# Attention scores in three single PSUM banks, row maxima in two pairs of their own, in a four-layer conditioned kernel

## The chip, the cores and the metric

The kernel runs on one core of a Trainium2 chip. The metric is device microseconds of one execution, start to end. Five engines of the core work side by side, each through its own list of instructions in order, and they wait for each other on semaphores only: TensorE (PE: matmuls and transposes, into PSUM), ScalarE (ACT), VectorE (DVE), GpSimd (POOL) and SyncE (SP, which here issues DMAs). PSUM is written here as eight banks of 128 partitions by 512 float32 each, numbered 0 to 7.

## The reference

Four layers follow each other on `x` of 8 batches by 512 tokens by 256 channels, each conditioned on a vector of 64 numbers for each batch: a transformer block, a gated feed-forward layer with quantized activations, a low-rank adapter whose weights come from the condition, and a layer norm. The change touches the attention of the first layer:

```python
def _attention(x, W_q, W_k, W_v, W_o):
    b, l, dm = x.shape
    d_head = dm // N_HEADS                       # 16 heads of 16 channels
    scale = sqrt(N_HEADS / dm)                   # 0.25
    q = split(x @ W_q.T)
    k = split(x @ W_k.T)
    v = split(x @ W_v.T)
    attn = jax.nn.softmax(scale * jnp.einsum('bnqd,bnkd->bnqk', q, k), axis=-1)
    o = jnp.einsum('bnqk,bnkd->bnqd', attn, v)
    o = o.transpose(0, 2, 1, 3).reshape(b, l, dm)
    return o @ W_o.T
...
x = x + a_alpha * _attention(_ada_rmsnorm(x, t, attn_gamma_w, attn_beta_w), W_q, W_k, W_v, W_o)
x = x + f_alpha * _swiglu(_ada_rmsnorm(x, t, ffn_gamma_w, ffn_beta_w), gate_w, hidden_w, out_w, out_b)
```

The second layer's last part matters too, because it overlaps the next batch's attention: each tile of 128 tokens is quantized with its own scale, turned, and multiplied with a ternary weight (`hq @ wq.T`).

## The kernel before

All engines run the same order of stages, written out by hand in `batch_order`: each stage is a generator for each engine, and `take(flow, n)` advances it by n pieces. The eight batches follow each other. In every batch come attention, its output projection, the feed-forward part (`swiglu`), then `geglu` with its four tiles t of 128 tokens; the next batch's norm, Q, K and V are fitted in between.

**Attention** has 16 steps for a batch. Step = 4 g + kc: a group g of four heads (two pairs) and a block kc of 128 keys. On PE a step has the following pieces.

- `scores(step, i)`, L628: for pair i of the group, two matmuls, one for each head of the pair. The two heads lie in the upper and the lower 64 rows of the array (`tile_position=(HALF * e, 0)`), so they run side by side, and each fills one bank of 512 queries. ACT then turns both banks with one `Exp` of 128x1024 into `PR` (L990).
- `products(step - 1)`, L640: four heads side by side in 32 columns each multiply `PR` with `VA` (V with ones beside it) and add up in bank 3 over the four key blocks. It comes one step late.
- `maxima(b, pair, t, k)`, L598: scores the other way round (queries on partitions) for two heads into two banks, and DVE reduces them to negated row maxima (L1255). They serve later steps: the maxima of groups 2 and 3 are made during steps 0 to 7 (`some` is true there), two units a step, those of groups 0 and 1 (`maxima_lead`) in the batch before.
- Small insertions: `rows_turned` (L587) turns the maxima into rows in steps 5 and 9 (ACT copies them out at L969, and SP stores them into the operand `QS`); `group_turned` (L650) turns the summed output of the previous group in steps 6, 10 and 14 (DVE divides it at L1277 and L1280). In steps 8 to 15 the next batch's norm turns its tiles (L526).

In the names of the order listings below, `QS`, `KS` are the stacked query and key operands, `OA` a group's output, `NMp` the maxima, `Q_1` and `QT_1` the quantized last tile and its turned form, `H` the normed input.

**Banks.** `attention_banks()` gives three pairs of banks (0, 4 and 6, each with the bank after it) in turn to whatever comes next: in steps 0 to 7 scores, unit, scores, unit, and in steps 8 to 15 scores, scores. `bank(k)` lets PE wait until the last reader of bank k has finished. Bank 3 holds the products; bank 2 takes all turns.

**Last tile.** The last tile of `geglu` of batch b - 1 lies in the first steps of batch b: step 0, then `turn(3)` (L774, after ACT has quantized it at L1054 and L1057), step 1, then `down(3)` (L783). `PR` shares its memory with that tile's buffers, so the exponentials of steps 0 and 1 wait for its stages: with `q_made` for the first, and with `down_done` for the second of a step. DVE finishes the tile at L1356.

Of the kernel before, what the change touches and what calls it, by code (L numbers as in the profile page):

```python
# [14 lines left out]
P = 128  # L15
# [5 lines left out]
TT = T // P  # L21
# [13 lines left out]
ROWS_AT = {5: 2, 9: 3}  # L35
# [73 lines left out]

BANKS = attention_banks()  # L110


# [108 lines left out]
def cond_seq(nc, x, cond_t, vec_t, row_t, wqk_t, wv_t, wo_t, wg_t, wh_t, wout_t, out_b, wup_t, wdown_t,  # L221
             hyper, wd_t, bdd_t, wu_t, bdu_t, bd, bu, lin_b, ln_w, ln_b, out):
    with ExitStack() as ctx:
# [194 lines left out]
        exped = signal("exped", pairs(HEADS, GP))  # L418
# [69 lines left out]
        def tensor(pe):  # L488
# [49 lines left out]
            def norm(b, kind, th):  # L538
                return turned(b, kind, th, (2, 2) if kind == "A" else (2 * th, 2 * th + 1))
# [76 lines left out]
            def attention(b):  # L616

                def scores(step, i):
                    g, kc = divmod(step, G)
                    pair, k = GP * g + i, BANKS[step][0][i]  # L620
                    if kc == 0 and i == 0:
# [3 lines left out]
                    bank(k + 1)  # L625
# [29 lines left out]
                for step in steps:  # L655
                    g, kc = divmod(step, G)
                    some = BANKS[step][1]
# [19 lines left out]
                group_turned(NG - 1, 6)  # L677
# [86 lines left out]
            def geglu(b):  # L764

                def turn(t):
                    k = 2 if t == TT - 1 else 4
# [10 lines left out]
                def down(t):  # L778
                    k = 2 if t == TT - 1 else 5
# [120 lines left out]
        def scalar(act):  # L900
# [80 lines left out]
            def attention(b):  # L981
                def exps(step, i):
                    if i == 0 and step >= 2:
                        act.wait_ge(*mixed.at(b, step - 2))
                    if step < 2 and b:
                        t = TT - 2 + step
                        act.wait_ge(*(q_made.at(b - 1, t) if i == 0 else down_done.at(b - 1, t)))
                    k = BANKS[step][0][i]
                    act.wait_ge(*scored.at(b, (step, 2 * i + 1)))
                    act.activation(PR[:, step % 2, 2 * i:2 * i + 2, :], psum[:, k:k + 2, :], ACT.Exp,  # L990
                                   scale=SOFTMAX_SCALE).then_inc(*exped.up(b, (step, i)))

                for step in steps:
                    exps(step, 0)
                    exps(step, 1)
# [3 lines left out]
                    if step in ROWS_AT:  # L999
                        rows_made_(b, ROWS_AT[step], 2)  # L1000
# [36 lines left out]
            def geglu(b):  # L1037

                def turn(t):
                    if t >= 2:  # L1040
# [3 lines left out]
                                   psum[:, 2 if t == TT - 1 else 4, :].bitcast(BF16),  # L1044
# [88 lines left out]
        def vector(dve):  # L1133
# [27 lines left out]
            def norm(b, kind, th):  # L1161
# [27 lines left out]
                def scaled(dst, c):  # L1189
                    g = vecs[:, gamma * KC + c, b:b + 1]  # L1190
                    bias = None if beta is None else vecs[:, beta * KC + c, b:b + 1]
                    src = psum[:, 2, 2 * P * c:2 * P * (c + 1)] if kind == "A" else psum[:, 2 * th + c, 0:2 * P]
# [73 lines left out]
            def attention(b):  # L1266
# [17 lines left out]
                for step in steps:  # L1284
                    g, kc = divmod(step, G)
                    some = BANKS[step][1]
                    if some:
                        maxima(b, *next(later), some[0])
                    if kc == 2 and g:
                        group_norm(g - 1, 2)  # L1290
                    if some:
                        maxima(b, *next(later), some[1])
# [5 lines left out]
                group_norm(NG - 1, 6)  # L1298
# [53 lines left out]
            def geglu(b):  # L1352

                def finish(t):
                    dve.wait_ge(*down_done.at(b, t))
                    dve.scalar_tensor_tensor(out=X1[:, t, :], in0=psum[:, 2 if t == TT - 1 else 5, 0:D], scalar=quant[:, t % 2, 2:3],  # L1356
# [137 lines left out]
        def gpsimd(pool):  # L1494
# [82 lines left out]
            def attention(b):  # L1577
                for step in steps:
                    if step + 1 in ROWS_AT:
                        parts(b, ROWS_AT[step + 1])  # L1580
# [52 lines left out]
        def sync(sp):  # L1633
# [86 lines left out]
            def attention(b):  # L1720
                for step in steps:
                    if step in ROWS_AT:
                        rows_stored_(b, ROWS_AT[step])
# [142 lines left out]
```

## Time and profile before

| what | value |
|---|---|
| median of 3 runs | 1412.5 us (1411.77 to 1425.95) |
| profiled execution | 1416.79 us, of which the span is 1415.0 us |
| busy share of the span: PE, DVE, ACT, POOL | 80%, 63%, 45%, 12% |
| instructions | 17939 |

The profiled execution lies 0.3% over the median. A busy share is an average over all stages. Attention is one stage of several in each of eight batches, so what counts for it is which wait ends last inside it.

### The profile page before, as it was taken

How to read it: one execution, taken by the hardware profiler on the slowest of the kernel's cores; microseconds unless marked ns; L12 is line 12 of the kernel's file. 1: busy time of each engine (PE TensorE's matmuls, PEld its weight loads, DVE VectorE, ACT ScalarE, POOL GpSimd, SP SyncE). 2: the span in 40 equal slices, each digit the busy share in tenths (PEclk: the TensorE clock that was granted, in tenths of full speed). 3: DMA queues.
4: the chain of work that ended last, by engine and by line, in shares of the span. 5: the costliest groups of instructions: out<-in, count | busy, mean ns of one | idle time of the engine just before them, and what ended most of it. 6: DMA issues, size and time to landing. Idle time of an engine off the chain costs nothing.

```text
span 1415.0 us, 17939 instructions
## 1 busy us (share of the span) xinstructions
PE 1134.1 (80%) x6538; PEld 738.6 (52%) x6538; DVE 892.4 (63%) x1535; ACT 637.8 (45%) x841; POOL 164.7 (12%) x233
## 2 busy tenths in 40 slices
PE   5348899789978988889888997898889988786552
PEld 4113666357634765376635663476437652674441
DVE  3565576566756675667666676667656764444897
ACT  1327225652466236732565246624663367334220
POOL 1610100010000100010001000100001000100455
PEclk9559999899999998999999999999999999997765
DMA  3940414121420432141323042134304221012421
GB/s 85 261 123 2 92 35 77 72 59 34 109 74 24 69 87 55 42 91 35 77 72 76 17 108 74 30 63 97 85 3 92 61 59 50 17 34 71 148 65 61
DMA packets 57845, 98.56 MB, mean 70 GB/s; under 512 B 9208, under 2 KB 27928, under 8 KB 57504
## 3 DMA queue, kind: packets, MB, share of 16 engines
q1 hardware_dynamic: 56000, 90.08, 25.8%
q0 software_dynamic: 1760, 7.34, 1.8%
q8 instruction: 54, 0.88, 0.3%
q14 instruction: 31, 0.25, 0.1%
HBM read 69.51 MB, written 27.30 MB: 68 GB/s over the span
## 4 chain that ended last, share of the span: by engine, by line
PE 57%; DVE 21%; ACT 8%; DMA 7%; issue 4%; SPq 2%; POOL 0%; POOLq 0%; ACTq 0%; DVEq 0%
PE psum L640 8%; PE psum L741 8%; PE psum L798 7%; PE psum L718 6%; PE psum L598 6%; DVE NM L1255 5%; DMA qk_parts<-QT 5%; PE psum L749 4%; PE psum L628 4%; ACT PR L990 4%; PE psum L804 3%; PE psum L526 2%; PE psum L558 2%; PE psum L783 2%; DVE y L1470 2%
## 5 line engine op out<-in xcount | busy, mean ns | idle before, releaser
L1255 DVE TENSOR_REDUCE NM<-psum 128x2 f32<-128x1024 f32 x256 | 306.9, 1219 | 149.5 <-PE psum L598 149.5
L990 ACT ACTIVATE PR<-psum 128x1024 f32<-128x1024 f32 x256 | 251.4, 1024 | 111.0 <-PE psum L628 87.7
L598 PE MATMUL psum<-KS,QS 48*128 48x512 f32 x512 | 132.2, 513 | 38.2 <-DMA KS<-qk_parts 19.4
L640 PE MATMUL psum<-PR,VA 128*32 128x512 f32 x1024 | 145.5, 642 | 6.6 <-ACT PR L990 6.1
L628 PE MATMUL psum<-QS,KS 50*128 50x512 f32 x512 | 112.0, 469 | 47.1 <-DVE NM L1255 40.3
L598 PEld LDWEIGHTS psum<-KS,QS 48*128 48x128 f32 x512 | 54.2, 203 | 124.3 <-issue 41.1
L1024 ACT ACTIVATE SG<-psum 128x512 f32<-128x512 f32 x64 | 38.1, 595 | 160.8 <-PE psum L749 160.8
L798 PE MATMUL psum<-WUP_high,Hh 128*128 128x512 f32 x256 | 109.3, 427 | 0.0
L798 PE MATMUL psum<-WUP_low,Hh 128*128 128x512 f32 x256 | 103.5, 404 | 0.0
L628 PEld LDWEIGHTS psum<-QS,KS 50*128 50x128 f32 x512 | 49.9, 198 | 98.1 <-DVE NM L1255 66.0
L1561 POOL CAST NMp<-NM 128x16 fp32r<-128x16 f32 x32 | 10.5, 329 | 724.5 <-DVE NM L1255 724.5
L1366 DVE TENSOR_TENSOR HV<-HV,psum 128x512 f32<-128x512 f32 x64 | 43.9, 686 | 77.4 <-ACT HV L1069 77.4
L718 PE MATMUL psum<-WOUT_high,PPh 128*128 128x256 f32 x256 | 78.5, 306 | 0.4 <-DVE PPl L1331 0.4
L1331 DVE TENSOR_TENSOR PPl<-PP,PPh 128x512 fp32r<-128x512 f32 x64 | 44.3, 692 | 47.6 <-ACT PPh L1028 47.6
L1328 DVE TENSOR_TENSOR PP<-SG,psum 128x512 f32<-128x512 f32 x64 | 44.0, 688 | 46.9 <-ACT SG L1024 44.8
L526 PE MATMUL psum<-ident,H 128*128 128x128 f32 x192 | 34.6, 308 | 48.4 <-DVE H L1183 40.0
L718 PE MATMUL psum<-WOUT_high,PPl 128*128 128x256 f32 x256 | 72.7, 284 | 0.0
L718 PE MATMUL psum<-WOUT_low,PPh 128*128 128x256 f32 x256 | 72.6, 284 | 0.0
L804 PE MATMUL psum<-WUP_high,Hl 128*128 128x512 f32 x256 | 69.8, 395 | 0.0
L1069 ACT ACTIVATE HV<-psum 128x512 f32<-128x512 f32 x64 | 37.7, 590 | 62.6 <-PE psum L804 62.6
L1028 ACT ACTIVATE PPh<-PP 128x512 fp32r<-128x512 f32 x64 | 40.4, 632 | 51.5 <-DVE PP L1328 51.5
L798 PEld LDWEIGHTS psum<-WUP_high,Hh 128*128 128x128 f32 x256 | 50.0, 195 | 16.4 <-issue 5.1
(191 smaller groups left out, 2337.3 us busy)
## 6 DMA issues: line engine op xcount, KB each, us to landing
qk_parts<-QT SPq DMA_DIRECT2D x32, 512.0 KB, 5.0
HW<-in_hyper SPq DMA_DIRECT2D x32, 512.0 KB, 3.8
QS<-qk_parts SPq DMA_DIRECT2D x96, 128.0 KB, 4.3
KS<-qk_parts SPq DMA_DIRECT2D x96, 128.0 KB, 4.1
XA<-in_x SPq DMA_DIRECT2D x8, 512.0 KB, 5.1
X<-in_x SPq DMA_DIRECT2D x8, 512.0 KB, 4.1
mid<-X SPq DMA_DIRECT2D x8, 512.0 KB, 2.7
x<-mid SPq DMA_DIRECT2D x8, 512.0 KB, 5.5
```

What stands on the lines that cost most here:

```text
L526: tr = pe.transpose(psum[:, banks[c], at + t2 * P:at + (t2 + 1) * P], XN[:, t, c * P:(c + 1) * P], ident[:, :])
L598: pe.matmul(psum[:, k + e, :], QS[rows, pair, t * P:(t + 1) * P], KS[rows, pair, :], start=True, stop=True, tile_position=(HALF * e, 0)).t ...
L628: pe.matmul(psum[:, k + e, :], KS[rows, pair, kc * P:(kc + 1) * P], QS[rows, pair, :], start=True, stop=True, tile_position=(HALF * e, 0)) ...
L640: mm = pe.matmul(psum[32 * j:32 * j + 32, 3, :], VA[:, kc, G * g + j, :], PR[:, kc % 2, j, :], start=kc == 0, stop=kc == TT - 1, tile_posi ...
L718: mm = pe.matmul(psum[:, bk, (t % 2) * D:(t % 2 + 1) * D], h[:, f % 2, t * P:(t + 1) * P], w[:, f, :], start=f == 0 and k == 0 and t % 2 == 0,
L741: pe.matmul(psum[:, bk, tok], w[:, kc, cols], Gh[:, kc, tok], start=kc == 0 and w is wh, stop=False)
L749: mm = pe.matmul(psum[:, bk, tok], wh[:, kc, cols], Gl[:, kc, tok], start=False, stop=kc == KC - 1)
L798: pe.matmul(psum[:, bk, :], Hh[:, kc, tok], w[:, kc, cols], start=kc == 0 and w is WUPh, stop=False)
L804: mm = pe.matmul(psum[:, bk, :], Hl[:, kc, tok], WUPh[:, kc, cols], start=False, stop=kc == KC - 1)
L990: act.activation(PR[:, step % 2, 2 * i:2 * i + 2, :], psum[:, k:k + 2, :], ACT.Exp, scale=SOFTMAX_SCALE).then_inc(*exped.up(b, (step, i)))
L1255: dve.tensor_reduce(NM[:, g, t, 2 * i:2 * i + 2], psum[:, k:k + 2, :], AX.X, ALU.max, negate=True).then_inc(*max_reduced.up(b, (pair, t)))
L1331: dve.tensor_tensor(PPl[:, i, :], PP[:, i, :], PPh[:, i, :].bitcast(F32), ALU.subtract).then_inc(*pp_low.up(b, f))
```

## The change

Scores now go one head to a bank: 16 steps of four single matmuls and four exponentials of 128x512, with banks 6, 7 and 2 in turn. The maxima get two pairs of banks for themselves, 0 with 1 and 4 with 5. On PE a step becomes two scores, a unit, the third score, the products of the step before, the fourth score, the insertions, the second unit. The insertions of steps 0, 1, 5 and 6 take the next bank in the scores' turn (`BETWEEN`): the last tile's turn (bank 7) and its product (bank 6), the rows in step 5 (bank 2), the group in step 6 (bank 7). The later ones use banks 4 and 5, which the maxima have left by then, and the norm of the next batch uses bank 0 in place of 2. The waits of the exponentials of steps 0 and 1 on the last tile are split accordingly.

```diff
 def attention_banks():
-    ring = itertools.cycle((0, 4, 6))
+    ring = itertools.cycle((6, 7, 2))
     table = []
     for step in range(HEADS):
-        some = step < HEADS - LEAD
-        score0, unit0 = next(ring), next(ring) if some else None
-        score1, unit1 = next(ring), next(ring) if some else None
-        table.append(((score0, score1), (unit0, unit1) if some else ()))
+        scores = tuple(next(ring) for _ in range(G))
+        table.append((scores, next(ring) if step in BETWEEN else None))
     return table
...
+BETWEEN = (0, 1, 5, 6)
 BANKS = attention_banks()
+MAXIMA_BANKS = (0, 4)
+TURN_BANK, DOWN_BANK = BANKS[0][1], BANKS[1][1]
+GROUP_BANK = (BANKS[6][1], 4, 4, 5)
+ROWS_AT = {5: (2, BANKS[5][1]), 9: (3, 5)}
...
-                    for e in range(2):
-                        rows = slice(HALF * e, HALF * e + STACK + 2)
-                        pe.matmul(psum[:, k + e, :], KS[rows, pair, kc * P:(kc + 1) * P], QS[rows, pair, :], start=True,
-                                  stop=True, tile_position=(HALF * e, 0)).then_inc(*scored.up(b, (step, 2 * i + e)))
-                    free[k] = free[k + 1] = exped.at(b, (step, i))
+                    rows = slice(HALF * e, HALF * e + STACK + 2)
+                    pe.matmul(psum[:, k, :], KS[rows, pair, kc * P:(kc + 1) * P], QS[rows, pair, :], start=True,
+                              stop=True, tile_position=(HALF * e, 0)).then_inc(*scored.up(b, (step, j)))
+                    free[k] = exped.at(b, (step, j))
...
-                    pe.wait_ge(*exped.at(b, (step, GP - 1)))
+                    pe.wait_ge(*exped.at(b, (step, G - 1)))
...
                     scores(step, 0)
+                    scores(step, 1)
                     if some:
-                        maxima(b, *next(later), some[0])
-                    scores(step, 1)
+                        maxima(b, *next(later), MAXIMA_BANKS[0])
+                    scores(step, 2)
                     if step:
                         products(step - 1)
+                    scores(step, 3)
                     if kc == 2 and g:
-                        group_turned(g - 1, 2)
+                        group_turned(g - 1, GROUP_BANK[g - 1])
                     if step in ROWS_AT:
-                        rows_turned(b, ROWS_AT[step], 2)
+                        rows_turned(b, *ROWS_AT[step])
                     if some:
-                        maxima(b, *next(later), some[1])
+                        maxima(b, *next(later), MAXIMA_BANKS[1])
...
-                    k = BANKS[step][0][i]
-                    act.wait_ge(*scored.at(b, (step, 2 * i + 1)))
-                    act.activation(PR[:, step % 2, 2 * i:2 * i + 2, :], psum[:, k:k + 2, :], ACT.Exp,
-                                   scale=SOFTMAX_SCALE).then_inc(*exped.up(b, (step, i)))
+                        if j == 0:
+                            act.wait_ge(*q_made.at(b - 1, t))
+                        elif j == 2:
+                            act.wait_ge(*q_turned.at(b - 1, t))
+                        elif j == 3:
+                            act.wait_ge(*down_done.at(b - 1, t))
+                    act.wait_ge(*scored.at(b, (step, j)))
+                    act.activation(PR[:, step % 2, j, :], psum[:, BANKS[step][0][j], :], ACT.Exp,
+                                   scale=SOFTMAX_SCALE).then_inc(*exped.up(b, (step, j)))
```

Three places of PE's list show what moves. The first is one step of the first half of a batch (steps 2 to 4), before: scores are L628, units L598, products L640.

```order
L628 MATMUL psum<-QS,KS 128x512 x2
L598 MATMUL psum<-KS,QS 128x512 x2
L628 MATMUL psum<-QS,KS 128x512 x2
L640 MATMUL psum<-PR,VA 32x512 x4
L598 MATMUL psum<-KS,QS 128x512 x2
```

The same step after the change, where scores are L629, units L601, products L641.

```order
L629 MATMUL psum<-QS,KS 128x512 x2
L601 MATMUL psum<-KS,QS 128x512 x2
L629 MATMUL psum<-QS,KS 128x512
L641 MATMUL psum<-PR,VA 32x512 x4
L629 MATMUL psum<-QS,KS 128x512
L601 MATMUL psum<-KS,QS 128x512 x2
```

The fourth score has moved behind the products; before, all four of a step stood ahead of them. The second place is steps 9 to 11 on PE, without units, before (rows L587, group L650, norm L526):

```order
L628 MATMUL psum<-QS,KS 128x512 x4
L640 MATMUL psum<-PR,VA 32x512 x4
L587 MATMUL psum<-ident,NMp 8x128 x4
L628 MATMUL psum<-QS,KS 128x512 x4
L640 MATMUL psum<-PR,VA 32x512 x4
L650 MATMUL psum<-ident,OA 128x128 x4
L526 MATMUL psum<-ident,H 128x128 x4
```

And after (rows L590, group L651, norm L529):

```order
L641 MATMUL psum<-PR,VA 32x512 x4
L629 MATMUL psum<-QS,KS 128x512
L590 MATMUL psum<-ident,NMp 8x128 x4
L629 MATMUL psum<-QS,KS 128x512 x3
L641 MATMUL psum<-PR,VA 32x512 x4
L629 MATMUL psum<-QS,KS 128x512
L651 MATMUL psum<-ident,OA 128x128 x4
L529 MATMUL psum<-ident,H 128x128 x4
L629 MATMUL psum<-QS,KS 128x512 x3
```

Here too the products stand between the third and the fourth score of a step, and the insertions come behind the fourth. The third place is step 1 of a batch with the last tile of the batch before around it, before:

```order
L774 MATMUL psum<-ident,Q_1 128x128 x8
L628 MATMUL psum<-QS,KS 128x512 x2
L598 MATMUL psum<-KS,QS 128x512 x2
L628 MATMUL psum<-QS,KS 128x512 x2
L640 MATMUL psum<-PR,VA 32x512 x4
L598 MATMUL psum<-KS,QS 128x512 x2
L783 MATMUL psum<-WDN,QT_1 128x256 x8
```

And after (turn L777, product of the last tile L786):

```order
L777 MATMUL psum<-ident,Q_1 128x128 x8
L629 MATMUL psum<-QS,KS 128x512 x2
L601 MATMUL psum<-KS,QS 128x512 x2
L629 MATMUL psum<-QS,KS 128x512
L641 MATMUL psum<-PR,VA 32x512 x4
L629 MATMUL psum<-QS,KS 128x512
L601 MATMUL psum<-KS,QS 128x512 x2
L786 MATMUL psum<-WDN,QT_1 128x256 x8
```

The fourth score of step 1 now stands between the products and the last tile's product.

## Rows read from the trace of the kernel before

**Rows 1.** The page's groups: line, engine, count; busy us, mean ns; idle before, releaser.

```profile
L1255 DVE TENSOR_REDUCE NM<-psum 128x2 f32<-128x1024 f32 x256 | 306.9, 1219 | 149.5 <-PE psum L598 149.5
L990 ACT ACTIVATE PR<-psum 128x1024 f32<-128x1024 f32 x256 | 251.4, 1024 | 111.0 <-PE psum L628 87.7
```

**Rows 2.** Chain that ended last, third batch: start us, us, what; first a plain step.

```profile
414.95 0.14 issue
415.08 0.51 PE psum L628 x2
415.59 0.99 PE psum L640 x8
...
417.08 1.24 DVE NM L1255
...
419.95 0.53 PE psum L587 x4
...
423.85 0.60 PE psum L650 x4
424.48 0.27 DVE rec L1277
424.77 0.42 DVE ON L1280
```

**Rows 3.** Timeline of ACT, same batch: start us, us, operation, count [idle before].

```profile
406.94 2.97 ACT L990 ACTIVATE PR<-psum 128x1024 f32<-128x1024 f32 x3 [2.84 <-PE psum L783]
...
427.01 1.02 ACT L990 ACTIVATE PR<-psum 128x1024 f32<-128x1024 f32 x1 [0.75 <-PE psum L628]
```

**Rows 4.** Timeline of PE and ACT in one step and after step 15, same batch.

```profile
415.08 0.51 PE L628 MATMUL psum<-QS,KS 50*128 50x512 f32 x2 [0.98 <-DVE NM L1255]
...
415.52 1.06 PE L640 MATMUL psum<-PR,VA 128*32 128x512 f32 x8
415.63 1.02 ACT L990 ACTIVATE PR<-psum 128x1024 f32<-128x1024 f32 x1 [0.60 <-PE psum L628]
...
416.65 0.60 ACT L998 ACTIVATE OA<-psum 128x512 f32<-128x512 f32 x1
...
446.20 0.50 PE L558 MATMUL psum<-Hh,WQK_high 128*128 128x512 f32 x1
...
447.80 1.07 PE L640 MATMUL psum<-PR,VA 128*32 128x512 f32 x8
```

**Rows 5.** Timeline of ACT, two copies of 512 columns behind each other.

```profile
391.54 0.58 ACT L1069 ACTIVATE HV<-psum 128x512 f32<-128x512 f32 x1
392.02 0.57 ACT L969 ACTIVATE MR<-psum 8x512 fp32r<-8x512 f32 x1
```

**Rows 6.** Timeline of the batch's start, with the last tile before it.

```profile
397.11 0.36 ACT L1095 ACTIVATE HO<-psum 128x256 f32<-128x256 f32 x1
...
399.83 0.80 ACT L1054 ACTIVATE HV<-HV,columns,quant 128x512 f32<-128x512 f32 x1
...
403.56 1.94 PE L640 MATMUL psum<-PR,VA 128*32 128x512 f32 x8
...
405.86 1.05 PE L783 MATMUL psum<-WDN,QT 128*128 128x256 bf16 x8
```

**Rows 7.** Timeline of ACT in the last batch, steps 7 and 15.

```profile
1185.24 1.02 ACT L990 ACTIVATE PR<-psum 128x1024 f32<-128x1024 f32 x1 [0.75 <-PE psum L628]
...
1201.34 1.94 ACT L990 ACTIVATE PR<-psum 128x1024 f32<-128x1024 f32 x2 [0.38 <-PE psum L628]
```

**Rows 8.** Busy time by stretches: PE, PEld, DVE, ACT, POOL; granted clock; DMA.

```profile
88.30:105.10 16.80, 14.92 (x60) 5.13 (x56) 8.53 (x8) 8.08 (x8) 0.00 (x0) 0.50 0.36 118
...
410.00:428.00 18.00, 12.98 (x90) 4.95 (x88) 12.37 (x12) 11.39 (x12) 0.42 (x2) 1.00 0.32 111
428.00:447.20 19.20, 17.57 (x122) 6.68 (x123) 11.49 (x29) 15.76 (x19) 2.53 (x6) 1.00 0.01 2
276.70:297.30 20.60, 19.08 (x126) 7.07 (x123) 11.55 (x29) 15.86 (x19) 2.37 (x6) 0.94 0.01 2
```

More of the change, by code:

```diff
@@ L34 @@
 LEAD = 8
-ROWS_AT = {5: 2, 9: 3}
 SOFTMAX_SCALE = 0.25
@@ L417, in cond_seq @@
         scored = signal("scored", pairs(HEADS, G))
-        exped = signal("exped", pairs(HEADS, GP))
+        exped = signal("exped", pairs(HEADS, G))
         mixed = signal("mixed", steps)
@@ L538, in norm @@
             def norm(b, kind, th):
-                return turned(b, kind, th, (2, 2) if kind == "A" else (2 * th, 2 * th + 1))
+                return turned(b, kind, th, (0, 0) if kind == "A" else (2 * th, 2 * th + 1))
             def norm_next(n):
@@ L616, in attention, with scores @@
             def attention(b):
-                def scores(step, i):
+                def scores(step, j):
                     g, kc = divmod(step, G)
-                    pair, k = GP * g + i, BANKS[step][0][i]
-                    if kc == 0 and i == 0:
+                    pair, e, k = GP * g + j // 2, j % 2, BANKS[step][0][j]
+                    if kc == 0 and j == 0:
                         pe.wait_ge(*stacks_loaded[g // 2].at(b))
@@ L656, in attention @@
                     g, kc = divmod(step, G)
-                    some = BANKS[step][1]
+                    some = step < HEADS - LEAD
                     if step == 0:
@@ L676, in attention @@
                 yield
-                group_turned(NG - 1, 6)
+                group_turned(NG - 1, GROUP_BANK[NG - 1])
                 yield
@@ L766, in turn @@
                 def turn(t):
-                    k = 2 if t == TT - 1 else 4
+                    k = TURN_BANK if t == TT - 1 else 4
                     tb = psum[:, k, :].bitcast(BF16)
@@ L778, in down @@
                 def down(t):
-                    k = 2 if t == TT - 1 else 5
+                    k = DOWN_BANK if t == TT - 1 else 5
                     pe.wait_ge(*qt_made.at(b, t))
@@ L981, in attention, with exps @@
             def attention(b):
-                def exps(step, i):
-                    if i == 0 and step >= 2:
+                def exps(step, j):
+                    if j == 0 and step >= 2:
                         act.wait_ge(*mixed.at(b, step - 2))
@@ L986, in exps @@
                         t = TT - 2 + step
-                        act.wait_ge(*(q_made.at(b - 1, t) if i == 0 else down_done.at(b - 1, t)))
-                    k = BANKS[step][0][i]
-                    act.wait_ge(*scored.at(b, (step, 2 * i + 1)))
-                    act.activation(PR[:, step % 2, 2 * i:2 * i + 2, :], psum[:, k:k + 2, :], ACT.Exp,
-                                   scale=SOFTMAX_SCALE).then_inc(*exped.up(b, (step, i)))
+                        if j == 0:
[7 more added lines that the diff above has]
+                                   scale=SOFTMAX_SCALE).then_inc(*exped.up(b, (step, j)))
                 for step in steps:
-                    exps(step, 0)
-                    exps(step, 1)
+                    for j in range(G):
+                        exps(step, j)
                     if step == G:
@@ L999, in attention @@
                     if step in ROWS_AT:
-                        rows_made_(b, ROWS_AT[step], 2)
+                        rows_made_(b, *ROWS_AT[step])
                     yield
@@ L1043, in turn @@
                     act.activation(QT16[t % 2][:, :, :].rearrange("p f t -> p (f t)"),
-                                   psum[:, 2 if t == TT - 1 else 4, :].bitcast(BF16),
+                                   psum[:, TURN_BANK if t == TT - 1 else 4, :].bitcast(BF16),
                                    ACT.Copy).then_inc(*qt_made.up(b, t))
@@ L1191, in scaled @@
                     bias = None if beta is None else vecs[:, beta * KC + c, b:b + 1]
-                    src = psum[:, 2, 2 * P * c:2 * P * (c + 1)] if kind == "A" else psum[:, 2 * th + c, 0:2 * P]
+                    src = psum[:, 0, 2 * P * c:2 * P * (c + 1)] if kind == "A" else psum[:, 2 * th + c, 0:2 * P]
                     return dve.tensor_scalar(dst, src, g, bias, ALU.mult,
@@ L1285, in attention @@
                     g, kc = divmod(step, G)
-                    some = BANKS[step][1]
+                    some = step < HEADS - LEAD
                     if some:
-                        maxima(b, *next(later), some[0])
+                        maxima(b, *next(later), MAXIMA_BANKS[0])
                     if kc == 2 and g:
-                        group_norm(g - 1, 2)
+                        group_norm(g - 1, GROUP_BANK[g - 1])
                     if some:
-                        maxima(b, *next(later), some[1])
+                        maxima(b, *next(later), MAXIMA_BANKS[1])
                     if kc == 0 and g >= 2:
@@ L1297, in attention @@
                 yield
-                group_norm(NG - 1, 6)
+                group_norm(NG - 1, GROUP_BANK[NG - 1])
                 yield
@@ L1579, in attention @@
                     if step + 1 in ROWS_AT:
-                        parts(b, ROWS_AT[step + 1])
+                        parts(b, ROWS_AT[step + 1][0])
                     yield
@@ L1722, in attention @@
                     if step in ROWS_AT:
-                        rows_stored_(b, ROWS_AT[step])
+                        rows_stored_(b, ROWS_AT[step][0])
                     yield
```

3 lines of the change are left out of this document (1 added, 2 removed).

## Prediction, before the run

> **What bounds the kernel now.** I read the page's groups first. DVE's reduction of the maxima (L1255) and ACT's exponential (L990) are the costliest of attention, and both sit idle before it for PE: 149.5 us and 87.7 us [rows 1]. So neither engine is full, and PE, at 80% of the span, is not waiting for data of another stage. Next the chain that ended last, inside the attention of the third batch, which stands for the others.
>
> In steps 2 to 7 the chain closes on itself [rows 2]: a release of 0.14, the second pair of scores 0.51, the products 0.99, then the unit behind them until DVE starts (415.59 + 0.99 = 416.58 to 417.08, 0.50), DVE's reduction 1.24. Sum 3.38 a step. The second scores wait for DVE because the three pairs of banks go round through scores and units alike. DVE works 2.44 of these 3.4 and ACT 2.05 [rows 1].
>
> I measure by the end of a step's last exponential, E. E(2) is 406.94 + 2.97 = 409.91 and E(7) is 427.01 + 1.02 = 428.03 [rows 3]: 18.12 for steps 3 to 7, of which 5 and 6 hold an insertion. After step 15 the last products begin at 447.80, behind six matmuls of the next batch's Q and K that began at 446.20 [rows 4]: 19.77 from E(7), so under 2.5 a step. There all six banks hold scores, PE runs ahead, and ACT is nearly full (15.76 of 19.20 [rows 8]).
>
> **The change, steps 3 to 7.** Scores no longer meet DVE, so the 3.38 loop is gone. What is late next follows from the new order of PE's list and from three banks. The third score of a step needs the bank that the last exponential of the step before leaves, and the products need that exponential too. Behind the products comes the fourth score, and the last exponential of this step needs that. The new loop, from E to E:
>
> - release to the third score: 0.14, as the issue row [rows 2]; I take 0.15.
> - third score to products: 415.08 to 415.52, 0.44 [rows 4].
> - products until the next matmul: 0.99 [rows 2].
> - fourth score to its exponential: 415.08 to 415.63, 0.55 [rows 4].
> - one exponential of 512 columns: no row has it. ACT's copy of 512 columns from PSUM takes 0.60 [rows 4]; two such behind each other are 0.48 apart [rows 5]. Here it stands alone behind a wait, so 0.60.
>
> Sum 2.73; with less rounding 2.72, which I use. Bounds: single matmuls instead of pairs may begin and drain sooner (a streaming pair passes in some 0.1 us less than one that waited), so 2.55 to 2.80. The other engines fit below it. ACT has four exponentials, 4 x 0.48 = 1.92. DVE keeps 2.44. On PE, from the products' end at 1.58 to the next release, 1.15 remain for the fourth score, a unit, two scores and a unit, some 0.24 each where they stream, the two scores side by side: about 0.9.
>
> The Trainium skill speaks against more and smaller instructions on ACT: its page "ScalarE: Activation LUTs", section "What ACT_TABLE_LOAD costs", gives each ACTIVATE 186 ns beside its columns, of which some 93 ns overlap with the next. By it four are 0.19 us longer in a step than two; by the rows 4 x 0.48 against 2 x 0.975 (the three of 2.97 [rows 3], less 1.02, halved) is no longer at all. Either way ACT stays below 2.72.
>
> Steps 3, 4 and 5 take 3 x 2.72 = 8.16. The rows' turn in step 5 takes bank 2 in the scores' turn, so the third score of step 6 waits for the copy of the rows on ACT. Counted from E(4): fourth score of step 5 at 1.58, drained at 2.01, turn 0.53 [rows 2], copy from about 2.71 to 3.30, third score of step 6 at 3.45, then 0.43 + 1.00 + 0.54 + 0.60: E(6) at 6.02, step 6 takes 3.30. In step 6 the group's turn takes bank 7, and the third score of step 7 waits until DVE has divided it: fourth score at 4.88, turn from 5.31, 0.70 later the reciprocal, 0.71 for both DVE operations [rows 2], third score at 6.87, E(7) at 9.44, step 7 takes 3.42. Together 14.88 against 18.12: **-3.24** a batch.
>
> **Steps 8 to 15.** No units there, so nothing is gained, but the same loop holds, since only three banks are left to scores (six before): 2.72 a step. The insertions behind the fourth score have about 0.5 of room before E; only step 10, with group and norm (0.60 and 0.6), overruns, by 0.45. Seven steps give E(14) at 7 x 2.72 + 0.45 = 19.49 behind E(7). The last products: fourth score at 1.58, drained 0.43 later, then the Q and K matmuls, 1.60 (446.20 to 447.80 [rows 4]): 3.61. Sum 23.10 against 19.77: **+3.33**. The bank conflict of group and norm in step 10 goes, and its gain is in this sum.
>
> **Start, steps 0 to 2.** Step 0's first score now takes bank 6, which hands over only after the hyper copy: 397.11 + 0.36 = 397.47 [rows 6]; before, bank 0 was free. With 0.15 + 0.54 its exponential begins at 398.16; the fourth needs the first's bank and begins at 399.61; ACT then scales the last tile at 400.10 in place of 399.83 [rows 6], 0.27 late. The third score of step 1 takes bank 7 behind the copy of the turned tile (403.45), so the products of step 0 begin at 404.1 in place of 403.56. They run at half clock there (1.94 for 1.06). Fourth score, unit and drain put the last tile's product at 406.4 in place of 405.86, the last exponential of step 1 at 407.5 to 408.1, the third score of step 2 behind DVE's finish at 408.6, products 409.0, E(2) = 411.13 against 409.91: **+1.22**.
>
> The other queues move nothing that is waited for: POOL's parts and SP's stores of the rows have a step or more in hand, and the tile's store is 0.6 later with over 15 us of cover before its data is used.
>
> **Sum.** 1.22 - 3.24 + 3.33 = +1.31 in each of the six batches 1 to 6: +7.9. The last batch has no norm and no Q and K in it: before, 1186.26 to 1203.28 [rows 7] is 17.02, after 8 x 2.72 = 21.76: 1.22 - 3.24 + 4.74 = +2.7. The first has no last tile ahead of it, and its first steps run at half clock (0.50 over 16.80 us that hold eight exponentials, so four steps [rows 8]), where both loops are longer: I take -2 for steps 1 to 4, -2 for 5 to 7, +3.33: about -0.6. Total +10.0. The profiled execution of 1416.8 would become 1426.8, and the median of 1412.5, which lies 0.3% below it, **1422.5**, 0.7% up.
>
> **Rivals.**
>
> *PE's clock falls more often.* In the second batch the same stretch of steps 8 to 15 had some of its time at 1.2 GHz (granted 0.94) and took 1.4 more (20.60 against 19.20 [rows 8]); the third batch shows PE busy 72% (12.98 of 18.00) in the stretch before. After the change PE waits more in steps 8 to 15 than its 17.57 of 19.20 now. If every batch met one such stretch there, 8 x 1.4 less the two that have it already is +8.4: 1431. Against it: at 72% the clock mostly stayed at 1.00 [rows 8], and I count about 2.0 of 2.72 busy. It decides if each batch shows a granted clock below 0.95 there.
>
> *PE is full in steps 3 to 7.* The 0.2 of room that I count there is spent if each of five waits costs 0.1 more than the rows show; then a step is 3.0 and the gain of five steps shrinks by 1.4, over eight batches +11: 1434. The clear distances of 0.24 between streaming pairs speak against it.
>
> *ACT sets the pace.* If the fourth score were there when the third exponential ends (1.45 behind E, where I count 2.12), steps would take 1.92 in the second half and DVE's 2.44 in the first: 5 x 2.44 + 0.7 = 12.9 and about 8 x 1.92 + 1.5 = 16.9, with the start -7 a batch: 1357. The 0.67 that are missing stand in the order of PE's list, so I give it little. By the fixed costs of the Trainium skill, "ScalarE: Activation LUTs", the same section, an exponential behind another would add 0.52 (186 + 427 - 93 ns), a step 2.08 and this rival 1367, an estimate.
>
> *The loop is at its lower bound.* 2.55 in place of 2.72 over some 12 steps a batch is -16: 1406. This is no other mechanism, but the low end of the first.
>
> **How the numbers follow.** The forecast as reasoned, sizes between 2.55 and 2.75, has 0.62 and covers 1406 to 1427; the clock 0.18, PE full 0.10, ACT 0.05, and 0.05 for what I have not seen, half each way. A measurement of this kernel tells about 1% from no change (its three runs spread over 1.0%), that is 1398 to 1427. Slower by over 1%: clock and PE full, 0.28, and a little of the forecast's upper edge, 0.32. Faster: ACT and half of the unseen, 0.06 after rounding. The rest, 0.62, is within 1%. The range runs from the lower bound of the loop to the dearest rival with a little on top, 1405 to 1437.
>
> **What would show it.** In the profile after: E to E of 2.7 in steps 3 to 5 and nearly the same in 8 to 15; the chain there going third score, products, fourth score, exponential, with DVE's reduction gone from it; ACT idle before the exponentials for PE in the second half, where it was full; the last products of the third batch's attention 1.3 later against its first exponential. Wrong would be: steps 8 to 15 at 2.1 to 2.4 (the loop has more slack than I see), or steps 3 to 5 still above 3.0 (another wait took DVE's place).

## The result and the profile after

The changed kernel takes 1427.75 us (median of 20 executions, 1420.61 to 1434.53) against 1413.36 (20 executions, 1408.63 to 1425.95): ratio 1.0093 [1.0072, 1.0114], slower by 0.9%. Forecast were 0.7% and 1422.5 us. The profiled execution took 1424.08 us (span 1422.3); that of before 1416.79 (span 1415.0), so the two profiles differ by 7.3 where the medians differ by 14.4. Attention is read stage by stage below; the size of the whole is taken from the medians.

The same two groups of the page of after, to be held against [rows 1]. Columns: line, engine, count; busy us, mean ns; idle before, releaser.

```profile
L1262 DVE TENSOR_REDUCE NM<-psum 128x2 f32<-128x1024 f32 x256 | 307.4, 1219 | 135.1 <-PE psum L601 135.1
L997 ACT ACTIVATE PR<-psum 128x512 f32<-128x512 f32 x512 | 272.8, 599 | 106.8 <-PE psum L629 76.7
```

DVE is idle 14 us less in front of its reductions and ACT's work has grown by 21 us in 512 pieces. Both still wait for PE. Next the chain of waits of after in the third batch: first step 4, a plain step of the first half (start us, us, what).

```profile
406.76 0.49 PE psum L629
407.25 1.00 PE psum L641 x8
408.25 0.42 PE psum L629
408.67 0.23 PE psum L601 x2
408.90 0.23 PE psum L629 x2
409.14 0.24 PE psum L601 x2
409.38 0.47 PE psum L629
...
417.88 0.61 ACT PR L997
418.49 0.04 issue
418.53 0.49 PE psum L629
419.02 0.99 PE psum L641 x8
420.02 0.48 PE psum L629 x2
420.50 0.59 ACT PR L997
421.09 0.04 issue
```

DVE's reduction has gone from the chain of [rows 2]. From 406.76 to 409.38 a step takes 2.62, and PE's own list fills it: third score, products, fourth score, unit, two scores, unit. In step 8, from 418.49 to 421.09, 2.60, the chain is the forecast loop: release, third score, products, fourth score, exponential. Both halves of the batch run at one pace, 2.6 a step, by two limits that happen to be equal.

The release shows on PE's weight loads in the timeline of after (start us, us, operation, count, idle before).

```profile
406.75 0.18 PEld L629 LDWEIGHTS psum<-QS,KS 50*128 50x128 f32 x1 [0.42 <-ACT PR L997]
...
421.13 0.18 PEld L629 LDWEIGHTS psum<-QS,KS 50*128 50x128 f32 x1 [0.89 <-ACT PR L997]
```

ACT's timeline in the same batch (the rows at 402.43 and 417.88 are the last exponential of one step and three of the next; the row at 437.75 is the four of step 15):

```profile
383.96 1.28 ACT L917 ACT_TABLE_LOAD   x1
...
386.44 2.06 ACT L997 ACTIVATE PR<-psum 128x512 f32<-128x512 f32 x4 [0.71 <-PE psum L629]
...
402.43 2.10 ACT L997 ACTIVATE PR<-psum 128x512 f32<-128x512 f32 x4 [1.99 <-PE psum L629]
...
417.88 2.06 ACT L997 ACTIVATE PR<-psum 128x512 f32<-128x512 f32 x4 [0.43 <-PE psum L629]
...
437.75 2.19 ACT L997 ACTIVATE PR<-psum 128x512 f32<-128x512 f32 x4 [0.48 <-PE psum L629]
```

PE's timeline in the same batch: the last tile's turn, the first products, the last tile's product, the last products.

```profile
390.01 1.03 PE L777 MATMUL psum<-ident,Q 128*128 128x128 bf16 x8 [2.19 <-ACT Q L1064]
...
392.93 1.93 PE L641 MATMUL psum<-PR,VA 128*32 128x512 f32 x8
...
395.95 1.89 PE L786 MATMUL psum<-WDN,QT 128*128 128x256 bf16 x8
...
440.83 1.07 PE L641 MATMUL psum<-PR,VA 128*32 128x512 f32 x8
```

E(2) is 402.43 + 0.60 = 403.03, E(7) 417.88 + 0.60 = 418.48, E(15) 437.75 + 2.19 = 439.94. The last products stand 440.83 - 386.44 = 54.39 behind the batch's first exponential; before it was 447.80 - 397.37 = 50.43 ([rows 4] and the windows below). The stretches between them, by windows (stretch, its length; busy time of PE, PEld, DVE, ACT, POOL; granted clock, DMA share, GB/s), after:

```profile
386.44:403.03 16.59, 14.11 (x57) 5.77 (x55) 6.74 (x7) 8.93 (x16) 0.00 (x0) 0.56 0.13 41
403.03:418.48 15.45, 15.29 (x89) 5.82 (x86) 12.55 (x13) 11.65 (x24) 0.43 (x2) 0.92 0.35 125
418.48:439.94 21.46, 20.73 (x117) 8.10 (x118) 11.04 (x29) 17.38 (x33) 2.53 (x6) 1.00 0.01 2
```

and the same three stretches of before, cut at its own E:

```profile
397.37:409.91 12.54, 8.67 (x54) 3.73 (x54) 6.98 (x8) 8.36 (x10) 0.00 (x0) 0.86 0.13 47
409.91:428.03 18.12, 13.10 (x90) 5.04 (x92) 12.37 (x12) 11.42 (x13) 0.42 (x2) 1.00 0.32 110
428.03:447.12 19.09, 17.46 (x122) 6.57 (x123) 11.49 (x29) 15.66 (x18) 2.53 (x6) 1.00 0.01 2
```

Look at the clock of the first rows. A mean of 0.86 between levels 0.50 (1.2 GHz) and 1.00 (2.4 GHz) over 12.54 means 2 x 0.14 x 12.54 = 3.5 us at half; a mean of 0.56 over 16.59 means 14.6. So 11 us more of this batch's start ran at the low clock; warm and warm_before, below, tell what such a stretch costs. Read the same way in all eight batches, means of batches 1 to 6:

| part of a batch | before | after | measured | forecast |
|---|---|---|---|---|
| first exponential to E(2) | 13.30 | 15.51 | +2.2 | with the next row +1.22 |
| its first exponential later behind the table load | 1.67 | 2.48 | +0.8 | |
| E(2) to E(7) | 18.12 | 14.74 | -3.4 | -3.24 |
| E(7) to E(15) | 19.59 | 21.47 | +1.9 | with the next row +3.33 |
| E(15) to the last products | 0.68 | 0.89 | +0.2 | |
| the rest of the batch | | | +0.3 | 0 |
| sum of a batch | | | +2.1 | +1.31 |

Six batches are +12.3 (forecast +7.9), the last batch +4.9 (+2.7), the first, with the load ahead of it, -9.9 (-0.6): +7.3, where the forecast has +10.0.

### The profile page after: what moved, and what is told of

The parts are those of the page before. It is cut to its first block, busy times and chain, and to the rows that moved or that the text cites. A ratio compares the mean times of both kernels' runs of the same rounds, so it can differ in the third digit from the quotient of the medians.

```text
span 1422.3 us, 17959 instructions
## 1 busy us (share of the span) xinstructions
PE 1191.5 (84%) x6538; PEld 763.5 (54%) x6538; DVE 892.6 (63%) x1535; ACT 658.1 (46%) x1097; POOL 165.9 (12%) x233
## 4 chain that ended last, share of the span: by engine, by line
PE 62%; DVE 15%; ACT 9%; DMA 8%; issue 3%; SPq 2%; POOL 0%; POOLq 0%; DVEq 0%; ACTq 0%
PE psum L629 9%; PE psum L641 9%; PE psum L744 7%; PE psum L801 7%; PE psum L721 6%; PE psum L601 5%; DMA qk_parts<-QT 5%; ACT PR L997 4%; PE psum L752 4%; PE psum L807 3%; SPq L1678 2%; PE psum L786 2%; PE psum L529 2%; PE psum L561 2%; DVE y L1477 2%
## 5 line engine op out<-in xcount | busy, mean ns | idle before, releaser
L997 ACT ACTIVATE PR<-psum 128x512 f32<-128x512 f32 x512 | 272.8, 599 | 106.8 <-PE psum L629 76.7
L629 PE MATMUL psum<-QS,KS 50*128 50x512 f32 x512 | 195.1, 502 | 22.5 <-ACT PR L997 9.2
L629 PEld LDWEIGHTS psum<-QS,KS 50*128 50x128 f32 x512 | 84.2, 199 | 191.2 <-ACT PR L997 129.5
L601 PE MATMUL psum<-KS,QS 48*128 48x512 f32 x512 | 151.3, 509 | 25.4 <-DMA KS<-qk_parts 18.3
L641 PE MATMUL psum<-PR,VA 128*32 128x512 f32 x1024 | 150.0, 661 | 0.7 <-ACT PR L997 0.7
L601 PEld LDWEIGHTS psum<-KS,QS 48*128 48x128 f32 x512 | 64.1, 208 | 64.8 <-DVE NM L1262 27.9
L529 PE MATMUL psum<-ident,H 128*128 128x128 f32 x192 | 34.7, 309 | 41.8 <-DVE H L1190 38.9
L1524 POOL TENSOR_SCALAR rms<-ss 128x2 f32<-128x2 f32 x48 | 11.3, 235 | 409.2 <-DVE ss L1184 408.5
```

The costliest lines, as they stand in the source:

```text
L529: tr = pe.transpose(psum[:, banks[c], at + t2 * P:at + (t2 + 1) * P], XN[:, t, c * P:(c + 1) * P], ident[:, :])
L601: pe.matmul(psum[:, k + e, :], QS[rows, pair, t * P:(t + 1) * P], KS[rows, pair, :], start=True, stop=True, tile_position=(HALF * e, 0)).t ...
L629: pe.matmul(psum[:, k, :], KS[rows, pair, kc * P:(kc + 1) * P], QS[rows, pair, :], start=True, stop=True, tile_position=(HALF * e, 0)).the ...
L997: act.activation(PR[:, step % 2, j, :], psum[:, BANKS[step][0][j], :], ACT.Exp, scale=SOFTMAX_SCALE).then_inc(*exped.up(b, (step, j)))
```

## The experiments

The kernel before ran beside the experiments: 1412.39 us (13 executions) beside split_exp, five_banks, five_ahead and ring_start, and 1408.87 (10) beside warm, warm_before, best1 and ahead_three. Each ratio is to the one that ran beside it. Where no ratio is given, the time is that of a single execution.

**split_exp.** The kernel before, with each exponential of two banks cut in two. It tells whether ACT's doubled count of instructions costs what steps 8 to 15 lose.

```diff
-                    act.activation(PR[:, step % 2, 2 * i:2 * i + 2, :], psum[:, k:k + 2, :], ACT.Exp,
-                                   scale=SOFTMAX_SCALE).then_inc(*exped.up(b, (step, i)))
+                    act.activation(PR[:, step % 2, 2 * i, :], psum[:, k, :], ACT.Exp, scale=SOFTMAX_SCALE)
+                    act.activation(PR[:, step % 2, 2 * i + 1, :], psum[:, k + 1, :], ACT.Exp,
+                                   scale=SOFTMAX_SCALE).then_inc(*exped.up(b, (step, i)))
```

> The kernel before with each exponential of two banks cut into two of one bank, nothing else moved. My theory (the order of PE's list and the three banks set steps 8 to 15, not ACT's count of instructions): steps 3 to 7 stay at 18.1 us, since DVE's loop sets them, and steps 8 to 15 go from 19.1 by at most 8 x 0.11 to 20.0; the whole is within 0.5% of before. The rival (more and smaller instructions on ACT are what costs): steps 8 to 15 go most of the way to the 21.5 of the changed kernel, +2.4 a batch, and the whole is 1% slower.

Measured: 1416.78 us, ratio 1.0035 [1.0004, 1.0066]. ACT's timeline at E(2), at E(7) and up to E(15) of the third batch:

```profile
407.90 0.59 ACT L991 ACTIVATE PR<-psum 128x512 f32<-128x512 f32 x1
...
426.00 0.59 ACT L991 ACTIVATE PR<-psum 128x512 f32<-128x512 f32 x1
...
444.53 0.59 ACT L991 ACTIVATE PR<-psum 128x512 f32<-128x512 f32 x1
445.01 0.61 ACT L990 ACTIVATE PR<-psum 128x512 f32<-128x512 f32 x1
445.49 0.62 ACT L991 ACTIVATE PR<-psum 128x512 f32<-128x512 f32 x1
```

And four whole exponentials in a row in the kernel before, steps 11 and 12 of its third batch:

```profile
436.77 3.77 ACT L990 ACTIVATE PR<-psum 128x1024 f32<-128x1024 f32 x4 [1.83 <-PE psum L628]
```

E(2) to E(7) is 426.59 - 408.49 = 18.10, as before. E(7) to E(15) is 446.11 - 426.59 = 19.52 against 19.09: +0.43 for 16 instructions more, where the change lost 2.4. So the count of instructions is a small part at most. It is not free where ACT paces: whole exponentials start some 0.91 apart there (four in 3.77), halves 0.48, and steps 9, 12 and 14 took 1.96 in place of 1.83. That is 0.05 to 0.07 for each instruction more; the other steps, which wait for PE, took in nearly all of theirs. By the figures of the Trainium skill ("ScalarE: Activation LUTs", section "What ACT_TABLE_LOAD costs": 186 ns for each ACTIVATE, some 93 of them covered by its neighbour) each would cost 0.093 and the 16 would have been 1.5 us, an estimate; this trace has less for each, and its 0.43 decides.

**five_banks.** The changed kernel with banks 1 and 5 given to the scores as well in steps 8 to 15, where the maxima have left them. The order of PE's list is untouched.

```diff
     for step in range(HEADS):
+        if step == HEADS - LEAD:
+            ring = itertools.cycle((6, 7, 2, 1, 5))
         scores = tuple(next(ring) for _ in range(G))
...
-GROUP_BANK = (BANKS[6][1], 4, 4, 5)
-ROWS_AT = {5: (2, BANKS[5][1]), 9: (3, 5)}
+GROUP_BANK = (BANKS[6][1], 4, 4, 4)
+ROWS_AT = {5: (2, BANKS[5][1]), 9: (3, 4)}
```

> The changed kernel with five banks (6, 7, 2, 1, 5) for the scores of steps 8 to 15, the order of PE's list as it is. My theory: the third score no longer waits for the last exponential of the step before, so its term (release and drain, 0.43) leaves the loop, which becomes 2.61 - 0.43 = 2.2 a step, and steps 8 to 15 take 17.7 to 18.5 in place of 21.5. If only the order counts and not the banks, 21.5 stays; if ACT's count of instructions counts, it stays too.

Measured: 1409.67 us. Window of E(7) to E(15) in the fifth batch:

```profile
720.98:741.28 20.30, 18.80 (x117) 7.05 (x118) 11.05 (x29) 17.40 (x34) 2.53 (x6) 1.00 0.01 2
```

ACT's timeline in steps 13 and 14 of it:

```profile
734.24 4.37 ACT L999 ACTIVATE PR<-psum 128x512 f32<-128x512 f32 x8 [0.47 <-PE psum L631]
```

The eight exponentials belong to both steps. Step 14 takes 2.18 (E(13) at 736.43 to E(14) at 738.61), and so does step 12: behind a step without an insertion the step came down as expected. Step 13, with the 0.47 of waiting in front of its exponentials, takes 2.67. The stretch did not come down as far, 20.30 in place of 17.7 to 18.5. Steps behind an insertion stayed at 2.6 to 3.1, since the insertion, the scores of the next step and its products all stand in one row behind the fourth score. The banks are one of two limits; the place of the fourth score is the other.

**five_ahead.** five_banks, and in steps 8 to 15 the fourth score ahead of the products.

```diff
                     scores(step, 2)
+                    if not some:
+                        scores(step, 3)
                     if step:
                         products(step - 1)
-                    scores(step, 3)
+                    if some:
+                        scores(step, 3)
```

> As five_banks, and in steps 8 to 15 the fourth score stands ahead of the products again. My theory: nothing of PE lies between two exponentials any more, ACT paces with 4 x 0.49, 1.95 to 2.05 a step, steps 8 to 15 take 16.2 to 17.5 in place of 21.5, and the whole is 25 to 40 us under the changed kernel, at or below the kernel before. The rival (ACT's instructions): still above 19.1 there and no gain on before.

Measured: 1396.18 us, ratio 0.9873 [0.9828, 0.9919], so it beats both kernels. Window of E(7) to E(15) in the fifth batch:

```profile
713.97:731.79 17.82, 17.62 (x118) 6.71 (x119) 11.04 (x29) 16.55 (x33) 2.53 (x6) 1.00 0.01 2
```

The chain of waits in it:

```profile
721.27 1.00 PE psum L643 x8
722.27 0.99 PE psum L631 x4
723.26 1.06 PE psum L643 x8
724.32 0.59 PE psum L531 x4
```

Nothing but PE is left in the chain: products and four scores, 1.99 a step, plus the insertions. The stretch takes 17.82, a little above the expected 16.2 to 17.5, and 1.3 under before. The start of every batch has 6.8 us of half clock. Not expected was another stretch of 6.8 us, 61 us behind the first exponential, in batch after batch; the window of the one in the fourth:

```profile
596.30:603.20 6.90, 6.01 (x28) 6.01 (x29) 3.44 (x7) 1.61 (x4) 2.85 (x2) 0.51 0.77 162
```

**ahead_three.** The same order of PE's list, but still with three banks: the order alone.

```diff
                     scores(step, 2)
+                    if not some:
+                        scores(step, 3)
                     if step:
                         products(step - 1)
-                    scores(step, 3)
+                    if some:
+                        scores(step, 3)
```

> The changed kernel with the fourth score ahead of the products in steps 8 to 15, but with its three banks as they are. My theory: the fourth score then needs the bank of the same step's first exponential, and the products stand behind it, so a loop of the same length forms (products 1.0, first score 0.54, first exponential 0.5, release 0.15, fourth score 0.43: 2.6 a step) and steps 8 to 15 stay at 21 to 22. If the order alone were the cause, they would fall to 18 as in five_ahead.

Measured: 1449.91 us. ACT's timeline in three steps of the third batch's second half:

```profile
436.81 2.06 ACT L1000 ACTIVATE PR<-psum 128x512 f32<-128x512 f32 x4 [1.67 <-PE psum L629]
439.48 2.07 ACT L1000 ACTIVATE PR<-psum 128x512 f32<-128x512 f32 x4 [0.60 <-PE psum L629]
442.73 2.06 ACT L1000 ACTIVATE PR<-psum 128x512 f32<-128x512 f32 x4 [1.19 <-PE psum L629]
```

Steps 12 to 15 take 2.67 and 3.25 in turn, and E(7) to E(15) is 23.66 in the third batch, at full clock (24.9 in batches with 3.4 us at half), against 21.47 in the change; I had expected 21 to 22. With three banks the fourth score waits for the first exponential of its own step, and ahead of the products it holds them up too. So the change's place for the fourth score fits its three banks; to do better takes banks and order together.

**ring_start.** The changed kernel with the scores' banks beginning at 7, so that step 0 does not wait for the hyper copy out of bank 6.

```diff
-    ring = itertools.cycle((6, 7, 2))
+    ring = itertools.cycle((7, 2, 6))
```

> The changed kernel with the scores' turn begun at bank 7 (7, 2, 6), so that step 0's first score finds its bank free and only its third waits for the hyper copy in bank 6. My theory of the start: the first exponential comes 0.6 to 0.8 earlier against the end of the last copy before it, and a batch gets shorter by that, 4 to 6 us in all; steps 3 to 15 unchanged at 14.4 and 21.5. If the start's cost is the clock alone, the batches don't get shorter by it in a regular way.

Measured: 1430.88 us. ACT at the start of the seventh batch:

```profile
1006.03 1.28 ACT L917 ACT_TABLE_LOAD   x1
...
1007.70 2.05 ACT L997 ACTIVATE PR<-psum 128x512 f32<-128x512 f32 x4
```

The first exponential is back at 1.67 behind the table load, where after has 2.48 and before 1.67: the 0.8 of that wait is real. The time is not better for it, as far as a single execution tells (the 20 of after spread over 14 us). In three batches the half clock reached on into steps 3 to 7, which took 17.35 there in place of 14.38. That is 9 us, where after loses 3 in the same way, so it ate the 6 us gained in seven batches.

**warm and warm_before.** The changed kernel, and the kernel before, with seven matmuls whose result nobody reads behind step 0 of batches 1 to 7, where PE waits 2.2 to 2.4 us for the last tile to be quantized. They cannot shorten any wait, so a gain can only come through the clock.

```diff
+                    if step == 0 and b:
+                        bank(3)
+                        for _ in range(7):
+                            pe.matmul(psum[:, 3, :], WQKh[:, 0, 0:P], WUPh[:, 0, 0:512], start=True, stop=True)
                     yield
```

> The changed kernel with seven more matmuls of 128x512 into bank 3, which nobody reads, behind step 0 of batches 1 to 7, where PE waits some 2.2 us for the last tile to be quantized. If the half clock in steps 0 to 2 is what makes the start dear (14.4 to 16.6 us from the first exponential to E(2), where 13.0 was predicted), the clock stays at 2.4 GHz there, E(2) comes after about 12, and the whole falls by 15 to 30 us. The rival (the new waits of the start cost it: bank 6 behind the hyper copy, bank 7 behind the turned tile) expects E(2) after 14 still and no gain.

> The same seven matmuls in the kernel before. If the clock's share of the start is the same kind of loss there, E(2) comes 1 to 2 us earlier than its 12.2 to 14.4 and the whole falls by 5 to 15 us, less than in the changed kernel, which has more half clock there (7 to 14 us a batch against 3 to 10). If the matmuls themselves are in the way, it gets slower.

Measured: warm 1398.95 us, ratio 0.9931 [0.9899, 0.9963]; warm_before 1402.0, ratio 0.9938 [0.9904, 0.9973]. Window from the first exponential to E(2) of the fourth batch in warm:

```profile
541.01:553.05 12.04, 10.62 (x65) 5.03 (x62) 6.86 (x7) 8.74 (x16) 0.00 (x0) 1.00 0.14 50
```

The same window in warm_before:

```profile
542.95:554.31 11.36, 9.01 (x61) 4.62 (x61) 6.98 (x8) 8.36 (x10) 0.00 (x0) 1.00 0.14 53
```

The granted clock is 1.00 in both (one batch of seven in warm and two in warm_before keep some half clock). E(2) to E(7) and E(7) to E(15) stay at 14.38 and 21.48 in the one, 18.11 and 19.09 in the other. With the clock up at the start the two kernels are level, 1398.95 against 1402.0. The same matmuls give the changed kernel 1.6% (1.0093 to 0.9931) and the kernel before 0.6%. The difference, 1.0%, is as large as the loss of the change, but the two intervals reach 0.3 to 0.4% to each side, so what is shown is that the clock makes a large part of the loss, not that it makes all of it.

The clocks of the single executions bear on the size. The mean granted clock of the 20 executions of after is 0.907, that of the 23 of before in this section 0.915; with mean spans of 1425 and 1409 us that is 266 and 239 us at half. At the start 6.8 us of it cost 14.40 - 12.04 = 2.4, and 13.7 cost 16.59 - 12.04 = 4.6 (batches of after against one of warm), a third of a microsecond for each. So the 27 us more are some 9 of the 16 us between these means, an estimate. Warm also has less half clock than warm_before (mean clock 0.930 against 0.925, some 13 us), so at an equal clock the changed kernel would stand a few microseconds behind.

**best1.** five_ahead, the banks of ring_start in the first half, and the seven matmuls.

> All that helped put together: the changed kernel with five banks and the fourth score ahead of the products in steps 8 to 15, the turn begun at bank 7, and the seven matmuls. My theory: steps 3 to 7 at 14.4, steps 8 to 15 at 17.8, E(2) after about 12: 30 to 45 us under the changed kernel, 1375 to 1395, under both kernels. If the clock falls elsewhere instead, no better than the 1396 of five_ahead.

Measured: 1365.05 us, ratio 0.9669 [0.9632, 0.9705], faster than expected. The three stretches of its fifth batch:

```profile
669.71:681.74 12.03, 10.81 (x65) 5.22 (x63) 7.24 (x9) 8.73 (x17) 0.00 (x0) 1.00 0.14 50
681.74:696.14 14.40, 14.01 (x85) 5.51 (x84) 12.36 (x13) 11.62 (x23) 0.42 (x2) 1.00 0.40 139
696.14:714.51 18.37, 18.14 (x120) 7.05 (x121) 11.04 (x29) 16.51 (x34) 2.53 (x6) 1.00 0.01 2
```

The sum of the effects agrees: from 1.0093, warm takes off 1.6% and five_ahead 2.2%, the 0.8 us of ring_start in seven batches is 0.4%, together 4.2%, and 1.0093 to 0.9669 is 4.2%. Its pieces do not, so this is partly luck. Steps 8 to 15 take 18.37 in place of the expected 17.8: with the turn begun at bank 7, step 8's first score meets bank 6, which step 7's last exponential still reads, and step 8 takes 2.77 where five_ahead has 1.96. At the start there were only the 6.8 us of five_ahead's half clock to win back. The rest came from behind the attention, 2.2 us a batch with ring_start's 0.8 in it, where five_ahead has its second stretch of half clock in each of batches 1 to 6 and best1 has one in the third batch alone, half as long.

## Why the prediction was right, and where it was not

**The mechanism in steps 3 to 15 was right.** DVE left the chain, the loop of third score, products, fourth score and exponential took its place, and both halves run at one pace. One term was mis-sized. The *release to the third score*, taken as 0.15 from the issue row of [rows 2], where DVE releases, is 0.04 to 0.05 where ACT does: an exponential ends at 421.09 and the weight load stands at 421.13. The others hold: third score 0.43 to 0.49, products 0.99, fourth score 0.48 to 0.53, exponential 0.60. So the loop is 2.61 in place of 2.72, inside its bounds. The steps with an insertion are too dear by the same 0.1 or less: steps 6 and 7 take 3.19 and 3.31 in place of 3.30 and 3.42, and the one with group and norm 3.11 in place of 3.17. At full clock steps 3 to 7 gain 18.12 - 14.38 = 3.74 in place of 3.24; the half clock left 3.4 of it. Steps 8 to 15 lose 2.6 to the last products (21.47 + 0.89 against 19.09 + 0.68) in place of 3.33, and less where before had some half clock of its own.

**The rival "PE is full" is true in part and cost nothing.** In step 4 the chain shown above is PE alone, but at 2.62, not at 3.0, so it lies level with the loop. The 0.2 of room that I counted was not there: behind the products, fourth score, unit, two scores and unit take 0.42 + 0.23 + 0.23 + 0.24 = 1.12 of PE, where I had 0.9. *ACT sets the pace* did not come: ACT is idle for PE before the fourth exponential of a plain step, and five_ahead shows that it takes two banks more and the fourth score in another place to get under 2.0. What I said of ACT's own price was misread: 0.975 apart for exponentials of 1024 columns comes from a row at the batch's start, and where ACT paces they stand 0.91 apart (split_exp), so splitting is not free there. In the loop, where ACT waits, it cost nothing.

**The start was mis-sized, +1.22 against +3.0.** Its waits were nearly right: 12.04 - 11.36 = 0.68 of them behind the first exponential, at full clock, and the 0.8 in front of it that ring_start gives back, together 1.5. The step that failed is the sentence that the first products run at half clock "there", with 3.4 us of it as before. In the third batch it was 14.6 us. Added up from 3 us ahead of the first exponential to E(2), batches 1 to 7 have 6.3 us of half clock on average before and 11.2 after. This is the rival of the clock, by its mechanism and its direction, but not at its place: I put it into steps 8 to 15, where the granted clock is 1.00 in every batch of after. My reason against it there did not hold either: I counted PE busy for 2.0 of 2.72, and the window above shows 20.73 of 21.46. The last batch lost 4.9 in place of 2.7 by the same start: 3.8 to E(2) (12.78 to 16.59, with 6.8 and 14.6 us at half).

**The first batch was mis-sized most,** -9.9 against -0.6, and mostly outside what I had priced. From its first exponential to its last products it gained 2.4 (50.58 to 48.21). In that, E(2) to E(7) gave 6.1 (20.75 to 14.64, with 6.7 us of half clock before and 0.6 after), for which I had taken 4 together with steps 1 and 2; the start and steps 8 to 15 took 3.7 back. Another 5.6 lie behind the last products (105.78 to 100.22 until the next batch's first exponential, with 10.2 us of half clock before and 3.4 after), and 2.0 ahead of its first exponential. For these two I had no term, and no run shows their cause.

**The number was right partly by luck.** The loop came out cheaper, the start dearer through a clock that the sum did not hold, and the first batch gave 9 us more than forecast (in the two profiles). Without the half clock a batch would stand at 1.5 - 3.7 + 2.4 + 0.2 = +0.4 in place of +1.31, which agrees with warm and warm_before being level. With the mechanism alone the forecast of +0.7% would have been too high.

What stays open is why the half clock lasts longer at the new start. Of the kernels with that start and without the matmuls, the change has 11.2 us of it on average, ring_start 11.0, ahead_three 10.7 and five_banks 9.8, but five_ahead 6.8; with the old start it is 6.3, and 5.9 in split_exp. So the start matters, and so does something else. In after the clock fell 3.3 us behind the first exponential in the three batches that have 6.8 us of it, and 1.9 to 2.7 behind it in the four that have 13.7 to 14.7; but in ring_start it fell 4.2 behind it in the three batches with the longest stretches, so the moment alone does not decide. Not tried was to move the start alone in time.

## What to carry to other kernels

Taking a slow reader out of a ring of buffers removes its wait, but the loop that is late next is set by how many buffers the fast pair keeps and by which operation stands behind which in the in-order list: here steps 8 to 15 took 21.5 us with three banks, 20.3 with five, 23.7 with three and the other order, and 17.8 with both. Work the new loop out from rows, term by term, in each stage where the old ring was shared; here it came within about 0.1 us a step. Then look at the granted clock of the short stretches where TensorE waits: an edit that is nearly level in waits can still lose over half of 1% through it, and the same kernel with its waiting engine kept busy is the test.

## What the hardware showed that I had not expected

- How long a half-clock stretch lasts is not set by the wait at its start alone. In the third batch of after the clock fell while PE waited 2.19 us for the last tile (turn at 390.01), and it stayed low to E(2) and beyond, though PE was busy 13.00 of these 14.63 us (a window of after):

```profile
388.40:403.03 14.63, 13.00 (x51) 5.47 (x52) 5.00 (x6) 6.97 (x13) 0.00 (x0) 0.50 0.13 43
```

- Half-clock stretches can lock to the work: in five_ahead, with batches 150.2 us apart, each of batches 1 to 6 had 6.83 us at its start and 6.8 at one and the same place behind attention. In the kernel after, with batches of 151.5 to 156.4, the length up to E(2) changed between 6.8 and 14.7.
- Seven matmuls that nobody reads, 1.89 us of work in a wait of 2.2 in each of seven batches, save 1.6% in the changed kernel (ratios 1.0093 and 0.9931, each to the kernel before beside it), some 23 us.
- Exponentials of 512 columns behind each other start 0.48 apart where ACT paces, those of 1024 columns some 0.91 (rows under split_exp): cutting one in two costs ACT 0.05 us.
